# Second group's front norm, turn and encoder among the first group's experts and ahead of its spikes

## What was changed

On GpSimd, group 1's inverse moves ahead of the first large weight remainder and of the load of a selection table. On ScalarE the three weight copies stand behind the relus of experts 2, 3 and 4 instead of 3, 5 and 7; the copy of group 1's turned rows moves behind expert 6's relu, and group 1's tanh ahead of group 0's. On VectorE group 1's normalised rows are written behind expert 2 instead of 4. On TensorE group 1's turn moves into expert 5, its encoder ahead of group 0's spikes, and one keep_warm product goes.

```diff
@@ GpSimd
                 piece_low_(2)
+                f_norm.pool_inverse(nc, pool, 1, exponent)
                 piece_low_(small)
                 after_attention0(pool)
                 pool.wait_ge(sel1_zeroed.sem, 1)
                 nc.gpsimd.dma_start(sel1[0:2 * (E1 + 1), :], sel1_d.bitcast(F32R)).then_inc(sel1_in.sem, 16)
-                f_norm.pool_inverse(nc, pool, 1, exponent)
                 pool.wait_ge(f_norm.rows.sem, f_norm.rows.upto(1))
@@ ScalarE
                 for e in range(E0):
                     relu(e)
-                    if e in (3, 5, 7):
-                        piece_high_(small + (e - 1) // 2)
+                    if e in (2, 3, 4):
+                        piece_high_(small + e - 1)
+                    if e == 6:
+                        front_turned(1)
                 tail_high(0)
-                front_turned(1)
+                front_tanh(1)
                 tail_tanh(0)
-                front_tanh(1)
                 front_input(1)
@@ VectorE
                     gated0(e)
-                    if e == 4:
+                    if e == 2:
                         front_rows(1)
@@ TensorE
                     expert_out(e - 2)
+                    if e == 5:
+                        front_turn(1)
                 for n in range(E0 - 2, E0):
                     expert_out(n)
-                front_turn(1)
                 tail_decode_rows(0)
-                keep_warm(bank_c, 1)
+                front_encode(1)
                 tail_spikes(0)
-                front_encode(1)
                 tail_decode(0)
```

## The program it belongs to

```python
x = x + jnp.tanh(g_xattn[0]) * _L0_xattn_ref(_layernorm(x, axis=-1), ctx_1024, ...)
x = x + jnp.tanh(g_ffn[0]) * _L0_ffn_ref(_layernorm(x, axis=-1), ...)
x = x + jnp.tanh(g_xattn[1]) * _L1_xattn_ref(_layernorm(x, axis=-1), ctx_1024, ctx_1024, ...)
x = x + jnp.tanh(g_ffn[1]) * _L1_ffn_ref(_layernorm(x, axis=-1), ...)

# _L0_ffn_ref: 8 experts, 2 of them per token, H = 256, M = 64
spikes_enc = sigmoid(inputs_embeds @ W_enc + b_enc)         # front: encoder
cont = spikes_enc @ W_s2c + b_s2c                           # front: input of the experts
probs = softmax(cont @ Wr + br)                             # front: logits, gates
gate = top-2 of probs, renormalised
h = relu(einsum('tm,emh->eth', cont, W1) + b1)              # hidden, relu
y = einsum('eth,ehm->etm', h, W2) + b2                      # expert_out
expert_out = einsum('etm,te->tm', y, gate)
spikes_moe = sigmoid(expert_out @ W_c2s + b_c2s)            # tail: spikes, tanh
decoded = spikes_moe @ W_dec + b_dec                        # tail: decode
return _layernorm(decoded, ln_g, ln_b)
```

## The kernel as it stood

| | us |
|---|---|
| kernel before, median of 3 runs | 141.9 (141.88 to 141.97) |
| span of the profiled execution, slowest core | 140.2 (cores 139.8 to 140.2) |
| TensorE busy | 130.4 (93%) |
| VectorE busy | 104.3 (74%) |
| ScalarE busy | 71.9 (51%) |
| GpSimd busy | 53.0 (38%) |

### Profiler output for the unedited kernel

How to read it: one execution, slowest core, us unless ns; L and a number is a source line. 1 busy time by engine, 2 the same in 40 slices (tenths; PEclk the granted TensorE clock), 3 DMA queues, 4 the chain that set the end, 5 groups by cost and what they waited for, 6 DMA issues and landing times.

```text
span 140.2 us, 3058 instructions; the slowest of 8 cores (139.8 to 140.2 us)
## 1 busy us (share of the span) xinstructions
PE 130.4 (93%) x1005; PEld 111.3 (79%) x1005; DVE 104.3 (74%) x345; ACT 71.9 (51%) x170; POOL 53.0 (38%) x65
## 2 busy tenths in 40 slices
PE   6986999998999999898999999979999999999992
PEld 2364778787676888445898999979999999999992
DVE  0489999998899661795778798699869757766673
ACT  3053799898567796626755663432333433332330
POOL 8506679899170979622750257200100000000000
PEclk9999999999999999999999999999999999999999
DMA  4775999100025498100000000000000010000001
GB/s 127 169 183 152 303 252 278 49 2 5 0 49 175 97 247 247 40 2 0 5 0 0 0 0 0 5 5 0 0 5 0 5 37 0 0 7 0 0 0 37
DMA packets 5073, 8.71 MB, mean 62 GB/s; under 512 B 671, under 2 KB 2848, under 8 KB 5040
## 3 DMA queue, kind: packets, MB, share of 16 engines
q1 hardware_dynamic: 4834, 8.16, 21.3%
q0 software_dynamic: 80, 0.29, 0.7%
q10 hardware_dynamic: 144, 0.07, 0.2%
HBM read 8.25 MB, written 0.26 MB: 61 GB/s over the span
## 4 chain that ended last, share of the span: by engine, by line
PE 71%; DVE 10%; POOL 10%; issue 4%; ACT 3%; DVEq 0%; POOLq 0%; ACTq 0%
PE bank L1665 14%; POOL a_p L597 9%; PE bank L305 8%; PE bank L306 8%; PE bank L307 8%; PE bank L1357 6%; PE bank L1519 5%; PE bank L1502 2%; PE bank L1368 2%; PE bank L139 2%; PE bank L1490 2%; PE bank L1430 1%; PE bank L1644 1%; PE bank L1545 1%; PE bank L1419 1%
## 5 line engine op out<-in xcount | busy, mean ns | idle before, releaser
L805 ACT ACTIVATE si<-bank 128x256 f32<-128x256 f32 x48 | 18.5, 385 | 32.3 <-PE bank L307 32.3
L1665 PE MATMUL bank<-l_w,gated 128*128 128x128 f32 x192 | 28.6, 274 | 0.0
L1130 DVE TENSOR_TENSOR gated<-bank,si 128x256 f32<-128x256 f32 x48 | 20.2, 420 | 6.8 <-ACT si L805 5.9
L1665 PEld LDWEIGHTS bank<-l_w,gated 128*128 128x128 f32 x192 | 25.1, 190 | 0.0
L305 PE MATMUL bank<-xh,w1l 128*128 128x256 f32 x48 | 17.9, 373 | 0.0
L597 POOL TENSOR_TENSOR a_p<-a_p 77x512 f16<-77x512 f32 x13 | 14.9, 1155 | 2.3 <-ACT a_p L696 2.0
L1357 PE MATMUL bank<-idle 128*128 128x512 bf16 x37 | 12.8, 460 | 1.2 <-DVE idle L1194 1.2
L306 PE MATMUL bank<-xl,w1h 128*128 128x256 f32 x48 | 13.6, 282 | 0.0
L307 PE MATMUL bank<-xh,w1h 128*128 128x256 f32 x48 | 13.5, 281 | 0.0
L307 PE MATMUL bank<-xh,w2h 128*128 128x256 f32 x48 | 13.4, 278 | 0.0
L306 PE MATMUL bank<-xl,w2h 128*128 128x256 f32 x48 | 13.4, 278 | 0.0
(11 more groups left out here) (215 smaller groups left out, 313.0 us busy)
## 6 DMA issues: line engine op xcount, KB each, us to landing
ring<-in_w SPq DMA_DIRECT2D x8, 384.0 KB, 9.8
l_w<-in_w SPq DMA_DIRECT2D x4, 384.0 KB, 8.2
wf<-in_wf SPq DMA_DIRECT2D x1, 526.5 KB, 4.3
ring<-in_ws SPq DMA_DIRECT2D x2, 256.0 KB, 7.5
we<-in_ws SPq DMA_DIRECT2D x1, 512.0 KB, 8.9
a_wa<-in_wa SPq DMA_DIRECT2D x3, 128.0 KB, 3.9
wl<-in_wl SPq DMA_DIRECT2D x1, 265.0 KB, 4.7
x<-in_x SPq DMA_DIRECT2D x1, 256.0 KB, 2.9
```

The costliest lines, as they stand in the source:

```text
L805: nc.scalar.activation(si[:, n % 2, :], bank_h1[n % 2][:, 0:GT], ACT.Silu).then_inc(si_ready.sem, 1)
L1130: nc.vector.tensor_tensor(out, bank_h2[n % 2][:, 0:GT], si[:, n % 2, :], ALU.mult)\
L1665: made = nc.tensor.matmul(sum_at(k, t), ag[:, n % 4, t * T:(t + 1) * T], w3[:, c * 128:(c + 1) * 128], start=first and (final or t == 0), ...
```

## Timing with the edit

Slower: a run takes 0.73% more time than it did.

The kernel after took 143.01 us (median of 5 runs, 142.92 to 143.14) against 141.92 us for the kernel before on the same chip (141.88 to 142.23): a ratio of 1.0073, 95% interval 1.0061 to 1.0086. By the ratio that is 1.04 us on 141.92; the two medians lie 1.09 us apart. The profiled execution has a span of 141.3 us (140.5 to 141.3 over the cores; before 139.8 to 140.2), and the granted TensorE clock is 0.999 to 1.000 on every core.

The account below looks back on a forecast made before the run. Bound by a chain across engines, from the first group's experts to the residual: +0.15 +0.2 +0.4 -0.35 = +0.4 us at the decode's end, partly slack, residual about +0.1 us. Predicted 142.0 us, 8 in 10 between 141.4 and 142.6.

Parts of the forecast that it names:

- what VectorE's earlier rows would release: On GpSimd: its bias sum had waited 0.84 us for the second group's rows, which now come sooner, so GpSimd frees earlier.
- no engine to be full there: Where the change acts, a chain across engines bounds the kernel and no single engine is full; no size given.
- the decode's give-back: At the decode on TensorE: it no longer waits for the encoder and starts by the tanh, giving back 0.35 us.
- The copies and the turn inside the experts: In the experts: three weight copies and the turned rows' copy ahead of the last relu delay the last expert 0.4 us.
- Spikes and tanh: Behind the experts: spikes start about 0.15 us later; their tanh waits about 0.2 us more for the second group's tanh.
- The slack at GpSimd: At the statistics, ready before GpSimd ended a weight remainder: 0.26 us of delay is free if GpSimd frees earlier.
- The slower way that was named: Last relu, behind three copies and turned rows, full 0.8 to 1.1 us late: 142.6 us; any slower outcome 0.32.

## Review

### Why the prediction was wrong

The forecast was 142.0 us, level with before; the kernel took 143.01, outside the range. It followed the right path, from the experts over spikes, tanh, decode and statistics to the residual, and missed the largest cost on it. The letters of the table are used again: A is the experts' stretch, from the turn of the gates to the split of the experts' sum; B runs from there to the decode's statistics, C from there to the residual.

**Main cause of the outcome.** GpSimd's inverse was put ahead of the first large weight remainder, and VectorE's normalised rows of the second group ahead by two experts, so that the rows now run during that remainder. VectorE was held until the remainder ended: the two rows took 1.54 us instead of 0.59, the gated product of expert 3 came at 49.53 instead of 48.43 us, and TensorE stood still 0.45 us in the experts. With the remainder moved behind the rows and all else of the change kept, the rows took 0.59 us, the experts' stretch fell from 9.34 to 8.83 us, and the ratio to before from 1.0073 to 1.0030. With only the GpSimd and VectorE part put into the kernel before, the rows took 1.53 us, the experts' stretch was 0.66 us longer, and the kernel took 0.27% more.

**The step that failed.** The forecast had a term for what VectorE's earlier rows would release (GpSimd's bias sum), and none for the rows themselves: it did not ask what GpSimd would be doing when they ran. The profile before did show it. The rows then ran at 49.87 us, after GpSimd's inverse and ahead of the bias sum, which waited for them, so GpSimd stood still during them. The new place was behind the product of expert 2 that ended at 48.06 us, and lay within the GpSimd remainder once that began behind the inverse. The forecast also took no engine to be full there, and in the experts that was wrong: from 46.38 to 52.78 us the chain that ended last before is TensorE's instructions alone, one behind the other without a pause, so a stall of TensorE could not be absorbed. A term put at nothing cost 0.51 us, by the run that took the hold away.

**The second step that failed, the decode's give-back.** The forecast was that the decode no longer waits for the encoder and gains 0.35 us. It had not waited for the encoder. TensorE's weight loads for the decode (tm is the tanh's result), before and then after:

```profile
55.03 1.00 PEld L1545 LDWEIGHTS bank<-half_w,tm 128*128 128x128 f32 x8
```

```profile
56.39 0.97 PEld L1546 LDWEIGHTS bank<-half_w,tm 128*128 128x128 f32 x8 [1.03 <-ACT tm L756]
```

The first load started 0.53 us after the tanh did before (54.50) and 0.52 us after it in the kernel after (55.87), and the first half of the tanh alone takes 0.48 us. The eight loads then ran without a pause in both, 1.00 and 0.97 us. So the decode went by the tanh in both kernels, and the encoder had only filled the wait, as the forecast itself says a few lines earlier. From the tanh's start to the decode's statistics it was 1.76 us before and 1.72 after: 0.04 given back, not 0.35. With the old order of encoder and tanh put back alone, the stretch from the split to the statistics went from 3.36 to 3.01 us, and the kernel took a ratio of 1.0043 instead of 1.0073.

**The copies and the turn inside the experts.** Forecast at +0.4 us, all of it for ScalarE's copies. With the hold taken away the stretch was 0.38 us longer than before. The size is right, in part by luck: 0.20 of it went when the weight copies were put back to their old places, and the trace puts most of the other 0.17 on the turn in TensorE's own order, for which the forecast had no term. In the kernel as measured the third copy cost next to nothing, since TensorE's stall hid it; this is worked out and no run shows it by itself: the hold alone made the stretch 0.66 us longer, which leaves 0.23 of the 0.89 us, about what the turn takes there. That is why the hold is worth 0.66 us in the kernel before and 0.51 in the changed one.

**Spikes and tanh.** Forecast: the spikes 0.15 us later and the tanh another 0.2. Counted from the split of the experts' sum, the tanh started 1.27 us later before (54.50 less 53.23) and 1.64 us after (55.87 less 54.23): +0.37. The sum is right, its parts a little off: the spikes were done 0.09 us later (55.56 less 54.23, against 54.47 less 53.23), and the tanh's wait behind the second group's made the other 0.28.

**The slack at GpSimd.** Forecast: 0.26 us free, since the statistics waited for a weight remainder until 57.29 us. Right: GpSimd ended its remainders at 56.58 us instead, and the stretch from statistics to residual shrank from 2.14 to 1.89 us.

Together, up to the decode's statistics: forecast +0.4 us, measured 0.51 for the hold, 0.38 inside the experts, 0.37 for spikes and tanh, less 0.04, which is +1.22 (A 0.89, B 0.33). The slack covered 0.25 of it.

**The other side.** The slower way that was named, the full lateness of the relus behind three copies, would have ended at 142.6 us and is not what happened. After the last copy ended at 50.61 us, the relus waited for TensorE again.

The Trainium skill, page "SBUF — State Buffer", section "Who interferes with whom", says that VectorE and GpSimd share one pair of ports as an exclusive lock: VectorE's copy, cast and tensor_scalar can, when their operands meet certain conditions, enter modes that take this pair, and whichever of the two engines issues first keeps the other out for its whole instruction. The trace agrees: GpSimd began at 47.43 us, the rows are tensor_scalar from 48.08 us on, and the second started 0.01 us after GpSimd ended. That the rows were in such a mode is inferred from this, and no run shows it by itself. An estimate from the profile before: the inverse takes 0.98 us and can start at about 46.4 us, behind the second group's statistics; a remainder of 1.83 us behind it ends near 49.2 us, and the rows, ready at 48.06, come about 1.1 us late.

The same section says that a VectorE instruction with at most one input in SBUF, outside such a mode, does not contend. Here too the trace agrees: with the remainder moved behind the rows, two gated products (one input from PSUM, one from SBUF) ran at 50.90 us during a remainder from 50.01 to 51.84 us and took 0.79 us together, the same as the pair at 46.25 us, when no remainder ran.

### What to carry to other kernels

When an instruction of VectorE or GpSimd is moved in time, lay the other engine's timeline beside its new place, and look at what kind of instruction it is: a collision cost more here than the move could gain. A product that fills a wait costs nothing where it stands: here moving the encoder to an earlier gap gained nothing, and it put its tanh ahead of the one on the path. Before counting on such a gain, look at what the next instruction waited for: the first weight load of the decode told it. Cutting the path at a few instructions that all versions share turned a change of five parts into a sum, which the timed ratios confirmed within 0.07 us; but two causes in one stretch can hide each other, as the stall hid the third copy.

### What the runs showed of the hardware

A held VectorE instruction appears as a long one: a 128x128 float32 tensor_scalar from SBUF to SBUF was recorded with 1279 ns instead of 338 to 348, with no idle time and no releaser. The hold was the same on all eight cores, 1.52 to 1.56 us for the pair in each of the three kernels that had it. The normalisation's statistics, which read the same activations from SBUF, were not held: at 45.70 us in the kernel after, during a GpSimd remainder from 45.37 to 46.38 us, the two took 0.49 us, against 0.48 for the next norm at 60.13 us, when no remainder ran.
